# Scatters without a bound: rows that do not end their run go to spare rows

## Chip, cores and metric

The kernel runs on one core of a Trainium2 chip. The metric is the device time of one execution in microseconds, as the median of several runs.

## What is computed

Four graph layers in turn over 50,000 nodes with 128 features (float32) and 25,000 edges. The edges come sorted by their destination `dst`, which is drawn as 50,000 u^2, so the low nodes have long runs of edges and the high nodes few or none.

```
h = relu(layernorm(x)); x = x + L0(h)   # three rounds: attention over the edges of a node, then an MLP 128-512-128
h = relu(layernorm(x)); x = x + L1(h)   # graph attention, 4 heads, softmax over the edges of a node
h = relu(layernorm(x)); x = x + L2(h)   # h + mean of h[src] over the edges of a node, then a linear layer
h = relu(layernorm(x)); x = x + L3(h)   # mean of h[src], two hidden layers of 128, a linear layer
...
a = e / z[dst];  rst = segment_sum(v[src] * a, dst)          # inside L0
...
agg = segment_sum(x[src], dst);  deg = segment_sum(1, dst)   # inside L2 and L3
```

Only nodes with at least one edge have a value that depends on edges; all others depend on their own row alone.

## The kernel before

**Tiling.** The 25,000 edges are padded to 25,600: 50 chunks of 512 edges, each 4 tiles of 128 edges, one edge per partition. The padding edges have the destination 50,000, a row of no node. Node rows lie in HBM tables of 50,176 rows of 512 bytes (`NP`). Phases, one after the other: `setup` (weights, L150), `start_tables` (node values that depend on no edge, for every table, L319), `attention_rounds` (three rounds, L527), `layer_1` (L936), `layer_2` (L1279), `layer_3` (L1617).

**An edge chunk.** GpSimd (POOL) issues indirect DMAs, one per tile: it gathers the rows of `src` (4 DMAs, buffers `hs` or `gs`) and in the rounds and layer 1 also those of `dst` (4 more, `hd` or `gd`) into SBUF. VectorE (DVE), ScalarE (ACT) and TensorE (PE) compute on the chunk; sums, maxima and softmax over a run of equal `dst` are scans along the free axis (L682, L704, L709 in the rounds, L1713 in layer 3) with a carry from chunk to chunk. The value at the last edge of a run is the value of its node. POOL then scatters the 4 tiles of `new` rows into the table that the next round or layer gathers from (`scatter`, L604, L1017, L1370), or into the output (L1672).

**Which rows are written.** `setup` computes `not_last` (1 where the next edge has the same `dst`) and `end_idx = dst + not_last * 2**20` (L242 to L245). An edge that does not end its run so gets an index far beyond the table. The scatters carry the bound `NP - 1` and skip such rows without an error.

**Order of the work.** Each engine runs its own hand-written list of stages (`run_slots`): in slot s a stage with lag l works on chunk s - l. On POOL these are `(6, scatter), (0, gather)` in the rounds, `(7, scatter), (0, gather)` in layer 1, `(0, gather), (3, scatter)` in layer 2 and `(0, gather), (5, scatter)` in layer 3. So in every slot POOL issues 12 indirect DMAs (8 in layers 2 and 3), 4 of them scatters. A gather waits for its buffers and for the gather of two chunks before; a scatter of chunk c waits for `new` of c (from DVE) and for the landing of the scatter of c - 2; and DVE waits for that landing too before it writes the same `new` buffer. DVE's chunk starts with statistics of the gathered rows (`spread_1` in the rounds, `spread` in the layers, all recorded at the helper's L100), which wait for the gather to land. At the end of a round and of a layer POOL waits until all scatters have landed, and only then the next gathers start.

**Loads.** SyncE (SP) issues all plain DMAs. In `setup` it issues 47 small loads (L208) on one semaphore, and DVE and PE start when all have landed.

Of the kernel before, what the change touches and what calls it, by code (L numbers as in the profile page):

```python
# [5 lines left out]
F32 = mybir.dt.float32  # L6
I32 = mybir.dt.int32
# [5 lines left out]
P = 128  # L13
D = 128
# [8 lines left out]
UNIT = 2 * CHUNK  # L23
UNITS = NP // UNIT
HIDDEN = 4 * D
HC = HIDDEN // P
# [4 lines left out]
GAP = -(2.0 ** 100)  # L31
SKIP = 1 << 20
QK_SCALE = float(D) ** -0.5
# [116 lines left out]
def setup(nc, w, inp):  # L150

    with ExitStack() as ctx:
# [10 lines left out]
        alloc(nc, ctx, t, "c_row4", [1, CHUNK])  # L163
        alloc(nc, ctx, t, "dst_next", [P, EDGE_CHUNKS * TILES], I32)
        alloc(nc, ctx, t, "not_last", [P, EDGE_CHUNKS * TILES])
        alloc(nc, ctx, t, "ps_row", [1, CHUNK], F32, "psum")
# [25 lines left out]
            (w["src_idx"][:, :], inp["src_t"][:, :]), (w["dst_idx"][:, :], inp["dst_t"][:, :]),  # L192
            (t["dst_next"][:, :], inp["dst_next_t"][:, :]),
        ]
# [29 lines left out]
        def _(v):  # L224
# [3 lines left out]
            for h in range(HEADS):  # L228
                for m in (t["block_src"], t["block_dst"]):
# [11 lines left out]

            v.tensor_tensor(t["not_last"][:, :], w["dst_idx"][:, :], t["dst_next"][:, :], ALU.is_equal)  # L242
            v.drain()
            v.scalar_tensor_tensor(w["end_idx"][:, :], t["not_last"][:, :], float(SKIP), w["dst_idx"][:, :],
                                   ALU.mult, ALU.add)  # L245
            v.wait_ge(t["pe_out"], 1)
# [280 lines left out]
def attention_rounds(nc, w, tabs, edges_x):  # L527
# [5 lines left out]
    with ExitStack() as ctx:  # L533
# [46 lines left out]
        def _(pool):  # L580
            for rnd in range(ROUNDS):
# [16 lines left out]
                def scatter(c, m):  # L598
                    g, k = base + c, m % 2
                    pool.wait_ge(t["new_ready"], g + 1)  # L600
                    if c >= 2:
                        pool.wait_ge(scattered[k], (g - k) * (DMA * TILES // 2))
                    for j in tiles:
                        pool.indirect_dma_start(  # L604
                            out=tabs[rnd + 1][:, :], out_offset=AX(ap=tile(w["end_idx"], c * TILES + j, 1), axis=0),
                            in_=tile(new[k], j), in_offset=None, bounds_check=NP - 1,
                            oob_is_err=False).then_inc(scattered[k], DMA)

# [327 lines left out]
def layer_1(nc, w, x1_tab, x2_tab, edges_2, edges_2b, x3_tab, x3_own):  # L936

    with ExitStack() as ctx:
# [56 lines left out]
        def _(pool):  # L996
# [14 lines left out]
            def scatter(c, m):  # L1011
# [4 lines left out]
                for j in tiles:  # L1016
                    pool.indirect_dma_start(  # L1017
                        out=x2_tab[:, :], out_offset=AX(ap=tile(w["end_idx"], c * TILES + j, 1), axis=0),
                        in_=tile(new[k], j), in_offset=None, bounds_check=NP - 1, oob_is_err=False)\
                        .then_inc(scattered[k], DMA)  # L1020

# [257 lines left out]
def layer_2(nc, w, x2_tab, edges_2, edges_2b, x3_tab, edges_3, x3_own, out):  # L1279
# [3 lines left out]
    with ExitStack() as ctx:  # L1283
# [68 lines left out]
        def _(pool):  # L1352
# [11 lines left out]
            def scatter(c, m):  # L1364
# [4 lines left out]
                for j in tiles:  # L1369
                    pool.indirect_dma_start(  # L1370
                        out=x3_tab[:, :], out_offset=AX(ap=tile(w["end_idx"], c * TILES + j, 1), axis=0),
                        in_=tile(new[k], j), in_offset=None, bounds_check=NP - 1, oob_is_err=False)\
                        .then_inc(scattered[k], DMA)

# [242 lines left out]
def layer_3(nc, w, x3_tab, edges_3, out):  # L1617

    with ExitStack() as ctx:
# [34 lines left out]
        def _(pool):  # L1654
# [11 lines left out]
            def scatter(c, m):  # L1666
# [4 lines left out]
                for j in tiles:  # L1671
                    pool.indirect_dma_start(  # L1672
                        out=out[:, :], out_offset=AX(ap=tile(w["end_idx"], c * TILES + j, 1), axis=0),
                        in_=tile(new[k], j), in_offset=None, bounds_check=NP - 1, oob_is_err=False)\
                        .then_inc(scattered[k], DMA)

# [151 lines left out]
def bass_four_graph_layers(nc, inp, out):  # L1828
    with ExitStack() as ctx:
# [15 lines left out]
        tab_0, tab_1, tab_2, x1_tab, x2_tab, x3_tab, x3_own, edges_x, edges_2, edges_2b, edges_3 = (  # L1845
            dram(n, r) for n, r in (("h0_table", NP), ("h1_table", NP), ("h2_table", NP), ("x1_table", NP),
                                    ("x2_table", NP), ("x3_table", NP), ("x3_own", NP), ("edges_x", EP),
                                    ("edges_2", EP), ("edges_2b", EP), ("edges_3", EP)))
# [39 lines left out]
```

## Time and profile before

| | us |
|---|---|
| median of 3 runs | 5269.19 (5268.41 to 5274.34) |
| profiled execution, its own time | 5261.08 |
| its span, first to last instruction | 5259.3 |
| DVE busy | 4534.7 (86%) |
| PE busy | 3965.0 (75%) |
| POOL busy | 3948.7 (75%) |
| ACT busy | 3678.7 (70%) |

Busy time is an average over phases with different limits. A POOL record of an indirect DMA is the time in which its descriptors are made, not the time in which the data moves; between two such records the profile shows a gap of 0.30 us put down to "issue", which isn't counted as busy. The landing is told separately, from the end of the issue to the last data.

### The profile page before, as it was taken

What the parts mean: (1) busy time and instruction counts of PE and PEld (TensorE: products, weight loads), DVE (VectorE), ACT (ScalarE), POOL (GpSimd) and SP (SyncE); (2) the same over time, 40 slices, a digit from 0 to 9 for tenths busy, and PEclk for the clock granted to TensorE, in tenths of its full rate; (3) what the DMA queues carried; (4) which work ended last, traced back from release to release, by engine and by line L of the source; (5) the groups of instructions that cost most, each with busy time, mean ns of one, the idle gap of its engine ahead of it and who ended that gap; (6) DMA issues with size and microseconds to landing.
All of it is one profiled execution on the core that took longest, in us unless ns stands there. A gap on an engine that the chain in (4) does not pass through costs nothing. (4 is left out here: it accounts for less than half of the span.)

```text
span 5259.3 us, 63832 instructions
## 1 busy us (share of the span) xinstructions
PE 3965.0 (75%) x13484; PEld 2086.9 (40%) x13484; DVE 4534.7 (86%) x14999; ACT 3678.7 (70%) x7316; POOL 3948.7 (75%) x3508
## 2 busy tenths in 40 slices
PE   1111289999969999987999996776767599978887
PEld 1111144444424444433444443444444355545554
DVE  6999899999969999978999996988888799977665
ACT  2333288999969999987999997766666588853222
POOL 5989767777757777756777775777777677767777
PEclk6555599999989999998999998877777799988888
DMA  7999711111111111111222222444444566642222
GB/s 238 345 341 346 240 33 41 45 45 46 43 31 38 43 44 45 46 33 45 56 59 62 62 63 75 157 155 164 157 167 144 168 204 207 211 154 62 65 67 55
DMA packets 257699, 605.08 MB, mean 115 GB/s; under 512 B 73950, under 2 KB 79550, under 8 KB 257316
## 3 DMA queue, kind: packets, MB, share of 16 engines
q1 hardware_dynamic: 148516, 402.73, 21.7%
q0 software_dynamic: 108800, 198.28, 14.6%
q8 instruction: 114, 1.87, 0.1%
q14 instruction: 269, 2.20, 0.1%
HBM read 288.90 MB, written 336.59 MB: 119 GB/s over the span
## 5 line engine op out<-in xcount | busy, mean ns | idle before, releaser
L594 POOL DMA_INDIRECT rounds_hd<-h_table,all_dst_idx x600 | 654.4, 1091 | 182.8 <-issue 181.9
L594 POOL DMA_INDIRECT rounds_hs<-h_table,all_src_idx x600 | 618.3, 1031 | 193.9 <-issue 181.9
L908 PE MATMUL rounds_ps_hid<-rounds_n,all_w 128*128 128x512 f32 x1200 | 615.2, 616 | 16.3 <-ACT rounds_hid L820 12.5
L604 POOL DMA_INDIRECT h_table<-rounds_new,all_end_idx x400 | 426.2, 1065 | 218.0 <-issue 119.4
L918 PE MATMUL rounds_ps_y<-rounds_hid,all_w 128*128 128x512 f32 x1200 | 568.7, 597 | 0.1
L519 PE MATMUL start_ps_cnt<-all_ones_row,start_count 1*128 1x1 f32 x400 | 93.0, 350 | 480.6 <-DVE start_count L477 480.6
L407 POOL DMA_INDIRECT start_gx<-in_x,all_dst_idx x200 | 360.3, 1801 | 98.4 <-issue 53.4
L820 ACT ACTIVATE rounds_hid<-rounds_ps_hid,all_b 128x512 f32<-128x512 f32 x600 | 395.4, 686 | 27.9 <-PE rounds_ps_hid L908 13.0
L918 PEld LDWEIGHTS rounds_ps_y<-rounds_hid,all_w 128*128 128x128 f32 x1200 | 219.5, 190 | 304.8 <-issue 284.9
L604 POOL DMA_INDIRECT x_table<-rounds_new,all_end_idx x200 | 213.5, 1068 | 108.8 <-issue 60.3
L1370 POOL DMA_INDIRECT x_table<-layer_new,all_end_idx x200 | 222.0, 1110 | 90.5 <-issue 63.1
L908 PEld LDWEIGHTS rounds_ps_hid<-rounds_n,all_w 128*128 128x128 f32 x1200 | 207.5, 193 | 204.4 <-ACT rounds_hid L820 88.2
L1007 POOL DMA_INDIRECT gat_gs<-x_table,all_src_idx x200 | 235.6, 1178 | 69.4 <-issue 58.8
L1007 POOL DMA_INDIRECT gat_gd<-x_table,all_dst_idx x200 | 239.0, 1195 | 61.0 <-issue 60.7
L519 PEld LDWEIGHTS start_ps_cnt<-all_ones_row,start_count 1*128 1x128 f32 x400 | 88.8, 322 | 485.0 <-DVE start_count L477 485.0
L1017 POOL DMA_INDIRECT x_table<-gat_new,all_end_idx x200 | 218.0, 1090 | 70.8 <-issue 60.2
L1672 POOL DMA_INDIRECT out<-layer_new,all_end_idx x200 | 222.1, 1110 | 61.8 <-issue 58.2
L100 DVE BATCH_NORM_STATS2 rounds_st<-rounds_hs 128x6 f32<-128x128 f32 x600 | 130.8, 280 | 151.3 <-DMA rounds_hd<-h_table,all_dst_idx 151.0
L1662 POOL DMA_INDIRECT layer_gs<-x_table,all_src_idx x200 | 201.0, 1005 | 70.8 <-issue 52.7
L1360 POOL DMA_INDIRECT layer_gs<-x_table,all_src_idx x200 | 192.2, 961 | 67.1 <-issue 53.0
L506 ACT ACTIVATE start_h<-start_x,start_sh,start_rs 128x128 f32<-128x128 f32 x392 | 156.0, 480 | 114.3 <-DVE start_sh L128 114.3
L869 PE MATMUL rounds_ps_v<-rounds_sq_s,all_mean_op 128*128 128x512 f32 x300 | 179.1, 681 | 49.2 <-DVE rounds_ve L699 47.5
(292 smaller groups left out, 12957.2 us busy)
## 6 DMA issues: line engine op xcount, KB each, us to landing
layer_xe<-edges SPq DMA_DIRECT2D x100, 256.0 KB, 4.8
start_x<-in_x SPq DMA_DIRECT2D x49, 512.0 KB, 5.4
h_table<-start_h SPq DMA_DIRECT2D x49, 512.0 KB, 6.4
h_table<-start_a SPq DMA_DIRECT2D x49, 512.0 KB, 5.1
h_table<-start_b SPq DMA_DIRECT2D x49, 512.0 KB, 6.1
x_table<-start_q SPq DMA_DIRECT2D x49, 512.0 KB, 3.5
x_table<-start_p SPq DMA_DIRECT2D x49, 512.0 KB, 4.5
gat_x<-x_table SPq DMA_DIRECT2D x49, 512.0 KB, 5.0
```

The lines of the kernel that those rows point to most:

```text
L407: pool.indirect_dma_start(out=tile(gx[m % 3], j), out_offset=None, in_=inp["x"][:, :], in_offset=AX(ap=tile(w["dst_idx"], c * TILES + j, 1 ...
L594: pool.indirect_dma_start(out=tile(rows, j), out_offset=None, in_=tabs[rnd][:, :], in_offset=AX(ap=tile(idx, c * TILES + j, 1), axis=0)).t ...
L604: pool.indirect_dma_start(out=tabs[rnd + 1][:, :], out_offset=AX(ap=tile(w["end_idx"], c * TILES + j, 1), axis=0), in_=tile(new[k], j), in ...
L820: a.activation(tile(hid[m % 2], j, CHUNK), ps_hid[j % 2][:, :], ACT.Gelu, bias=w["b1"][:, j:j + 1]).then_inc(t["gelu_done"], 1)
L908: pe.matmul(ps_hid[j % 2][:, :], tile(w["w1"], j), n3[m % 2][:, :], start=True, stop=True)\
L918: last = pe.matmul(t["ps_y"][:, :], tile(w["w2"], j), tile(hid[m % 2], j, CHUNK), start=j == 0, stop=j == HC - 1)
L1007: pool.indirect_dma_start(out=tile(rows, j), out_offset=None, in_=x1_tab[:, :], in_offset=AX(ap=tile(idx, c * TILES + j, 1), axis=0)).then ...
L1017: pool.indirect_dma_start(out=x2_tab[:, :], out_offset=AX(ap=tile(w["end_idx"], c * TILES + j, 1), axis=0), in_=tile(new[k], j), in_offset ...
L1360: pool.indirect_dma_start(out=tile(gs[m % 3], j), out_offset=None, in_=x2_tab[:, :], in_offset=AX(ap=tile(w["src_idx"], c * TILES + j, 1), ...
L1370: pool.indirect_dma_start(out=x3_tab[:, :], out_offset=AX(ap=tile(w["end_idx"], c * TILES + j, 1), axis=0), in_=tile(new[k], j), in_offset ...
L1662: pool.indirect_dma_start(out=tile(gs[m % 3], j), out_offset=None, in_=x3_tab[:, :], in_offset=AX(ap=tile(w["src_idx"], c * TILES + j, 1), ...
L1672: pool.indirect_dma_start(out=out[:, :], out_offset=AX(ap=tile(w["end_idx"], c * TILES + j, 1), axis=0), in_=tile(new[k], j), in_offset=No ...
```

## The change

Each table that is scattered into, and the output, gets 1,024 further rows behind its 50,176 (`ROWS`). An array from the host gives every edge a row among these, so that the 1,024 edges of two neighbouring chunks all have different ones. `setup` loads it (one more load of 100 KB) and computes `end_idx = dst + not_last * (spare - dst)`, with two more DVE operations. The scatters lose their bound: each of their 128 rows is now written, to its node if it ends a run, else to its spare row, which nobody reads. The output is cut to 50,000 rows by the host as before.

```diff
@@ -22,6 +22,7 @@
+ROWS = NP + 2 * CHUNK
@@ -29,7 +30,6 @@
-SKIP = 1 << 20
@@ -161,8 +161,8 @@
-        alloc(nc, ctx, t, "dst_next", [P, EDGE_CHUNKS * TILES], I32)
-        alloc(nc, ctx, t, "not_last", [P, EDGE_CHUNKS * TILES])
+        alloc(nc, ctx, t, "dst_next spare", [P, EDGE_CHUNKS * TILES], I32)
+        alloc(nc, ctx, t, "not_last to_spare", [P, EDGE_CHUNKS * TILES])
@@ -190,7 +190,7 @@
-            (t["dst_next"][:, :], inp["dst_next_t"][:, :]),
+            (t["dst_next"][:, :], inp["dst_next_t"][:, :]), (t["spare"][:, :], inp["spare_t"][:, :]),
@@ -240,9 +240,11 @@
+            v.tensor_tensor(t["to_spare"][:, :], t["spare"][:, :], w["dst_idx"][:, :], ALU.subtract)
             v.drain()
-            v.scalar_tensor_tensor(w["end_idx"][:, :], t["not_last"][:, :], float(SKIP), w["dst_idx"][:, :],
-                                   ALU.mult, ALU.add)
+            v.tensor_tensor(t["to_spare"][:, :], t["to_spare"][:, :], t["not_last"][:, :], ALU.mult)
+            v.drain()
+            v.tensor_tensor(w["end_idx"][:, :], t["to_spare"][:, :], w["dst_idx"][:, :], ALU.add)
@@ -603,8 +605,7 @@
                         pool.indirect_dma_start(
                             out=tabs[rnd + 1][:, :], out_offset=AX(ap=tile(w["end_idx"], c * TILES + j, 1), axis=0),
-                            in_=tile(new[k], j), in_offset=None, bounds_check=NP - 1,
-                            oob_is_err=False).then_inc(scattered[k], DMA)
+                            in_=tile(new[k], j), in_offset=None).then_inc(scattered[k], DMA)
@@ -1016,8 +1017,7 @@
                     pool.indirect_dma_start(
                         out=x2_tab[:, :], out_offset=AX(ap=tile(w["end_idx"], c * TILES + j, 1), axis=0),
-                        in_=tile(new[k], j), in_offset=None, bounds_check=NP - 1, oob_is_err=False)\
-                        .then_inc(scattered[k], DMA)
+                        in_=tile(new[k], j), in_offset=None).then_inc(scattered[k], DMA)
...
@@ -1843,8 +1841,8 @@
-            dram(n, r) for n, r in (("h0_table", NP), ("h1_table", NP), ("h2_table", NP), ("x1_table", NP),
-                                    ("x2_table", NP), ("x3_table", NP), ("x3_own", NP), ("edges_x", EP),
+            dram(n, r) for n, r in (("h0_table", NP), ("h1_table", ROWS), ("h2_table", ROWS), ("x1_table", ROWS),
+                                    ("x2_table", ROWS), ("x3_table", ROWS), ("x3_own", NP), ("edges_x", EP),
@@ -1878,10 +1876,11 @@
+    arrays["spare_t"] = tiles(np.tile(np.arange(NP, NP + 2 * CHUNK, dtype=dst.dtype), EDGE_CHUNKS // 2))
     arrays["dst_ext"] = np.concatenate([np.full(1, -1, dst.dtype), ext[:EP]])
     inp = {n: nc.dram_tensor(f"in_{n}", a.shape, mybir.dt.from_np(a.dtype), kind="ExternalInput").ap()
            for n, a in arrays.items()}
-    out = nc.dram_tensor("out_0", (NP, D), F32, kind="ExternalOutput").ap()
+    out = nc.dram_tensor("out_0", (ROWS, D), F32, kind="ExternalOutput").ap()
```

## Rows read from the trace of the kernel before

**Rows 1.** Stretches of round 2, layers 1, 2, 3: us, busy by engine, clock, DMA share, GB/s
```profile
1572.00:2360.00 788.00, 723.70 (x1988) 319.59 (x1986) 701.65 (x2108) 716.27 (x1265) 588.48 (x548) 0.99 0.16 41
3314.00:4118.00 804.00, 561.03 (x2068) 336.01 (x2067) 696.42 (x2253) 529.11 (x1243) 629.73 (x540) 0.78 0.48 158
4157.00:4689.00 532.00, 487.00 (x2522) 309.78 (x2520) 503.56 (x2382) 468.83 (x1049) 394.67 (x380) 1.00 0.66 203
4736.00:5245.00 509.00, 420.05 (x1823) 275.27 (x1821) 355.35 (x1445) 136.91 (x284) 395.76 (x372) 0.84 0.23 64
```

**Rows 2.** Waits in 1700 to 2200 us (round 2): total, times, longest
```profile
DVE rounds_st L100 <- DMA rounds_hd<-h_table,all_dst_idx: 26.9, 29, 2.4
```

**Rows 3.** The scatters of the rounds, L604: ns min/median/max
```profile
L604 POOLq MOVE  x600: 29/29/29, 700.0 to 3226.1; - x150
L604 POOL DMA_INDIRECT h_table<-rounds_new,all_end_idx x400: 980/1002/1502, 700.8 to 2363.9; - x134
DMA to landing us min/median/max: 2.1/2.2/3.7
```

**Rows 4.** The gathers of the rounds, L594, the same columns
```profile
L594 POOL DMA_INDIRECT rounds_hd<-h_table,all_dst_idx x600: 940/944/1942, 626.5 to 3163.9; - x150
```

**Rows 5.** Timeline of POOL, round 2: start us, duration us
```profile
1572.82 1.14 POOL L604 DMA_INDIRECT h_table<-rounds_new,all_end_idx  x1 [15.26 <-DVE rounds_new L726]
...
1902.97 1.30 POOL L604 DMA_INDIRECT h_table<-rounds_new,all_end_idx  x1 [0.30 <-issue]
...
1908.45 1.94 POOL L594 DMA_INDIRECT rounds_hs<-h_table,all_src_idx  x1 [0.31 <-issue]
...
1920.40 1.02 POOL L604 DMA_INDIRECT h_table<-rounds_new,all_end_idx  x1 [0.30 <-issue]
...
1936.47 1.30 POOL L604 DMA_INDIRECT h_table<-rounds_new,all_end_idx  x1 [0.30 <-issue]
...
1942.03 0.98 POOL L594 DMA_INDIRECT rounds_hs<-h_table,all_src_idx  x1 [0.30 <-issue]
...
1948.33 1.48 POOL L594 DMA_INDIRECT rounds_hd<-h_table,all_dst_idx  x1 [0.30 <-issue]
...
1952.62 1.29 POOL L604 DMA_INDIRECT h_table<-rounds_new,all_end_idx  x1 [0.30 <-issue]
...
2360.09 0.98 POOL L604 DMA_INDIRECT h_table<-rounds_new,all_end_idx  x1 [3.30 <-DVE rounds_new L726]
```

**Rows 6.** Timeline of DVE beside it
```profile
1908.34 1.26 DVE L709 TENSOR_TENSOR_SCAN rounds_u<-rounds_d,rounds_u,rounds_ve 128x512 f32<-128x512 f32 x1
...
1937.79 0.87 DVE L100 BATCH_NORM_STATS2 rounds_st<-rounds_hs 128x6 f32<-128x128 f32 x4 [0.58 <-DMA rounds_hd<-h_table,all_dst_idx]
...
1941.98 1.30 DVE L709 TENSOR_TENSOR_SCAN rounds_u<-rounds_d,rounds_u,rounds_ve 128x512 f32<-128x512 f32 x1
...
1947.78 1.28 DVE L682 TENSOR_TENSOR_SCAN rounds_mg<-rounds_att,rounds_mg,all_run_gap 128x512 f32<-128x512 f32 x1
```

**Rows 7.** Timeline of POOL, last chunk of layer 3 (padding edges alone)
```profile
5249.51 0.98 POOL L1672 DMA_INDIRECT out<-layer_new,all_end_idx  x1 [0.30 <-issue]
```

**Rows 8.** DMA queue of the indirect DMAs: packets, MB, share of 16 engines
```profile
q0 software_dynamic: 108800, 198.28, 14.6%
```

**Rows 9.** Timeline of POOL, a chunk of layer 3
```profile
5013.40 1.67 POOL L1672 DMA_INDIRECT out<-layer_new,all_end_idx  x1 [0.30 <-issue]
```

**Rows 10.** Timeline of DVE beside it
```profile
5010.75 0.87 DVE L100 BATCH_NORM_STATS2 layer_st<-layer_gs 128x6 f32<-128x128 f32 x4 [1.34 <-DMA layer_gs<-x_table,all_src_idx]
...
5013.03 1.25 DVE L1713 TENSOR_TENSOR_SCAN layer_sum<-layer_same,layer_sum,layer_sT 128x512 f32<-128x512 f32 x1
```

**Rows 11.** Timeline of SP's queue in setup
```profile
22.09 0.43 SPq L208 DMA_DIRECT2D all_l_b<-in_L_gnn_b_fc  x1
```

**Rows 12.** Timeline of DVE in setup
```profile
30.51 0.37 DVE L244 SCALAR_TENSOR_TENSOR all_end_idx<-setup_not_last,all_dst_idx 128x200 int32<-128x200 f32 x1
32.27 0.16 DVE L247 COPY all_bqkv<-setup_ps_a 128x3 f32<-128x3 f32 x1 [1.39 <-PE setup_ps_b L289]
```

More of the change, by code:

```diff
@@ L1371, in scatter @@
                         out=x3_tab[:, :], out_offset=AX(ap=tile(w["end_idx"], c * TILES + j, 1), axis=0),
-                        in_=tile(new[k], j), in_offset=None, bounds_check=NP - 1, oob_is_err=False)\
-                        .then_inc(scattered[k], DMA)
+                        in_=tile(new[k], j), in_offset=None).then_inc(scattered[k], DMA)
             run_slots(pool, EDGE_CHUNKS, EDGE_CHUNKS, [
@@ L1673, in scatter @@
                         out=out[:, :], out_offset=AX(ap=tile(w["end_idx"], c * TILES + j, 1), axis=0),
-                        in_=tile(new[k], j), in_offset=None, bounds_check=NP - 1, oob_is_err=False)\
-                        .then_inc(scattered[k], DMA)
+                        in_=tile(new[k], j), in_offset=None).then_inc(scattered[k], DMA)
             run_slots(pool, EDGE_CHUNKS, EDGE_CHUNKS, [
```

## The prediction

> **What bounds the kernel now.** I read the busy time by stretch first. In no edge phase does one engine stand at its limit: in round 2 DVE is busy 89% and POOL 75%, in layer 1 87% and 78%, in layer 2 95% and 74%, in layer 3 70% and 78% [rows 1]. But POOL's share leaves something out: each of its indirect DMAs is followed by 0.30 us of "issue" in which it waits for no one [rows 5]. A chunk of the rounds has 12 such DMAs. Without any hindrance it takes 4 x 1.00 us for the scatters (their median [rows 3]), 8 x 0.945 for the gathers (median [rows 4]) and 12 x 0.30, which is 15.2 us. Between 1700 and 2200 us POOL has no other idle time than "issue", and DVE waits for a gather 29 times, 26.9 us in all, in about 30 chunks [rows 2]. So POOL comes last in the rounds, with DVE less than 1 us behind it.
>
> The next thing to see is how long a chunk really takes, from its first scatter to that of the next chunk. The chunk of 1936.47 takes 16.15 us, that of 1902.97 takes 17.43 [rows 5]. I measured all chunks of the three rounds in this way (those of round 2 run from the first to the last row of [rows 5], 50 chunks). Of the first 44 of each round most take 16.1 to 16.2, and 10, 13 and 6, so 29 of 132, take 17.0 or more, 17.46 in the mean: 1.32 more than the short ones, 38 us in all.
>
> Both lengths come from DVE's scans. In the short chunk the sixth gather starts at 1948.33, 0.55 us after the scan L682 has started (1947.78, 1.28 long), and takes 1.48 instead of 0.94 [rows 5, 6]: it is held until the scan is over. In the long chunk the first gather starts at 1908.45, 0.11 us after the scan L709, and takes 1.94, a full us more [rows 5, 6]. In the short chunk the same gather starts only 0.05 us after that scan (1942.03 against 1941.98) and takes 0.98: not held. So 0.06 us decides over 1.3 us. Since DVE starts each chunk when the last gather has landed (1937.79, after a wait of 0.58 [rows 6]), the two engines keep the same phase from chunk to chunk.
>
> The Trainium skill names the mechanism (SBUF — State Buffer, "Who interferes with whom"): an instruction of VectorE with two inputs in SBUF contends with one of GpSimd that reads SBUF, and the one that starts first holds the shared port. The rows agree for the gathers that start inside a scan.
>
> **The change, part by part.**
>
> *The bound goes.* The trace has no scatter without a bound. The nearest rows: a scatter with it takes 980 ns at least and 1002 in the median [rows 3], a gather without it 940 and 944 [rows 4]. So the scatter after the change costs between 0 and 0.06 us less. Two things can make that difference, the bound or the direction. For the bound: the scatter carries a register move that no gather has (29 ns, 600 times for 600 scatters [rows 3]). And the cost doesn't hang on what is skipped: in the last chunk of a layer all 128 rows are skipped, and the scatter still takes 0.98 [rows 7]. So it is a fixed piece of work for each instruction, as a check on a list of indices would be, and rows that are now written cost POOL no more than skipped ones. I see nothing that would make the scatter longer. I take 0.04 us (the difference of the minima) and keep 0 and 0.06 as ends. The move itself is worth nothing: the gap before a scatter is 0.30 as before a gather [rows 5], so it lies behind the DMA before it.
>
> The Trainium skill says of a DMA from GpSimd that two cores share it, one writing the read descriptors and the other the write descriptors (GPSIMD Engine Reference, "When to use GPSIMD"). 
>
> *What 4 x 0.04 = 0.16 us for each chunk is worth.* Rounds, short chunks: the sixth gather would start 0.16 earlier, 0.39 after the scan's start, be held until the same moment, and the chunk ends as before. Worth 0. Rounds, long chunks: the first gather would start at about 1908.29 instead of 1908.45, ahead of the scan at 1908.34. Each long chunk that so turns short is worth 1.32. Not all of the 29 will turn, since other orders of the two engines may arise. I take two in three, 19 chunks: -25 us, with 0 and -38 as ends. Layer 1: POOL is the fuller of the two once its gaps are counted, and the holds fall in changing places, so half of 0.16 for each of 50 chunks: -4 (0 to -8). Layer 2: DVE is busy 95% there [rows 1] and hides the saving: 0. If POOL were the bound there too, it would be -8. Layer 3: the fourth scatter starts at 5013.40 inside the scan L1713 (5013.03, 1.25 long) and takes 1.67 instead of 0.98 [rows 9, 10]. What the three before it save goes into the hold, and only its own 0.04 remains: 43 x 0.04 = -2 (to -7 if all of it remained). The ends of layers 1 and 3, where scatters follow each other alone, and the last scatters of the rounds: 7 + 7 + 3 chunks x 0.16 = -3.
>
> *Spare rows are written.* 8,125 of the 25,600 rows of one pass don't end their run (counted from the input's `dst`), in six passes 48,750. The queue confirms that they move nothing today: 3,400 indirect DMAs of 128 rows of 512 bytes would be 222.8 MB, and it moved 198.28 [rows 8], 24.5 less. The change so adds 25 MB, an eighth, to a queue that takes 14.6% of the engines' time: 1.8% more of it, where the DMA share of the edge phases is 0.16 to 0.66 [rows 1]. It is hidden by the chunk's own 10 to 16 us: a scatter lands after 2.2 us in the median, 3.7 at most [rows 3], and POOL needs it two chunks later. DVE waits for it in layer 3, where it has 30% to spare. On the path lies only the last landing of each of the six passes, today of a chunk whose rows are all skipped. I give it 0.1 us each, +0.6, and as the upper end 1.5 each (the span between median and maximum), +9.
>
> *Setup.* One more load: SP issues a load in 0.43 us plus a gap of 0.05 [rows 11], and all wait for the last, so +0.5. Two more DVE operations like L244, 0.37 each [rows 12]: 0.74 plus two short drains, ahead of a wait for PE of 1.39 us [rows 12], so hidden. Were that wait gone, they would cost +0.9.
>
> **The sum.** -25 - 4 - 2 - 3 + 0.6 + 0.5 = -33 us. Against the profiled execution's own time of 5261.1 us (span 5259.3) this gives 5228. The median of the runs lies 8.1 us above that execution, so the forecast for the median is 5269.2 - 33 = 5236 us, 0.6% faster.
>
> **The rivals.**
>
> *The direction makes the 0.04, not the bound.* For it: the one pair of operations in the trace differs in both, and I have no third. Against it: the extra move, and the flat 0.98 of a scatter that writes nothing. Then POOL saves nothing, and only +1 (to +10) remains: 5270, range 5262 to 5279. No measurable difference.
>
> *More than the forecast.* If all 29 long chunks go and the saving isn't absorbed (132 + 50 + 50 chunks x 0.16 = 37 us), the time is 5269 - 75 = 5194. Against it: the holds of the short chunks, which absorb it.
>
> *The phase slips the wrong way: slower.* Place: the rounds' first gather against the scans L704 and L709. Today 103 of 132 chunks start it in a gap of 0.05 us. If the earlier start lands it inside a scan and it loses the port to the next one, a short chunk becomes a long one, +1.32 each. Leaving the 25 of the forecast out, the rest of the sum is -8; from 14 more long chunks than now the kernel is slower by over 0.2%, with 40 more it is 5269 - 8 + 53 = 5314, with all 103 it is 5397. For it: the margin is 0.06 us wide and the change moves it by 0.16. Against it: earlier means ahead of the scan L709, and the scan before it, L704, ends just then, so the gather would be held for 0.1 us at most.
>
> *The extra writes slow the landings.* At 9 us at most it is inside the second case.
>
> **How the numbers follow.** Chances: forecast (5215 to 5258) 0.45; direction, no change 0.27; more than the forecast (5190 to 5215) 0.08; phase slips the wrong way (5280 and up) 0.20. A measurement of this kernel tells 0.2%, 10.5 us, from no change. Faster by more: 0.45 + 0.08 = 0.53; within: 0.27; slower: 0.20. The range goes from 5200, below which I leave 0.05, to 5284, above which I leave 0.15. The forecast's own range is 5215 to 5258.
>
> **What would show it.** The scatters' minimum in L604, L1017, L1370 and L1672 falls from 980 to about 940 ns and the median from 1002 to about 960, with no MOVE (step one; at 980 the second case holds). Short chunks of the rounds still take 16.1 us, and fewer than 29 of 132 take 17 or more; if short ones have become 16.0 the hold doesn't absorb. Layer 2 keeps its length, layer 3 loses about 3 us. The indirect queue moves 222 to 223 MB, and landings stay near 2.2 us. The start of the first gather moves by 0.5 us. The prediction fails if the scatter's length doesn't change, or if the long chunks become more.

## The result and the profile after

The kernel after takes 5224.32 us (median of 4 runs, 5222.07 to 5227.1), the kernel before beside it 5270.57 (4 runs, 5268.41 to 5274.34). The ratio is 0.9912, with a 95% interval of 0.9895 to 0.9929: 46 us or 0.9% faster, 12 us below the forecast of 5236. The profiled execution took 5227.1 us (span 5225.1), 34 us less than that of before.

The same four stretches of the kernel after (us, busy time of PE, PEld, DVE, ACT and POOL, clock, DMA share, GB/s) answer to [rows 1]:

```profile
1568.00:2356.00 788.00, 724.43 (x1989) 320.36 (x1987) 700.58 (x2108) 715.71 (x1265) 586.85 (x552) 0.99 0.16 47
3290.00:4094.00 804.00, 561.26 (x2068) 334.98 (x2068) 696.61 (x2253) 529.23 (x1244) 628.39 (x542) 0.77 0.48 163
4132.00:4664.00 532.00, 487.46 (x2522) 310.54 (x2522) 503.48 (x2385) 469.37 (x1049) 400.15 (x380) 1.00 0.66 210
4710.00:5219.00 509.00, 411.54 (x1827) 269.52 (x1825) 355.90 (x1447) 137.25 (x284) 391.72 (x376) 0.86 0.24 72
```

They look like those of before: POOL loses 16 ns in each scatter and starts the next chunk sooner, so its share stays. The time must be looked for in the lengths of chunks and layers. Next the indirect DMAs of the rounds, scatters and then gathers, against [rows 3, 4], and the layers' scatters (ns min/median/max, first and last start):

```profile
L606 POOL DMA_INDIRECT h_table<-rounds_new,all_end_idx x400: 965/984/1448, 703.4 to 2354.0; - x134
L606 POOL DMA_INDIRECT x_table<-rounds_new,all_end_idx x200: 965/1001/1404, 2436.0 to 3205.5; - x100
DMA to landing us min/median/max: 2.2/2.3/4.3
L596 POOL DMA_INDIRECT rounds_hs<-h_table,all_src_idx x600: 940/958/1996, 624.9 to 3137.0; - x150
L596 POOL DMA_INDIRECT rounds_hd<-h_table,all_dst_idx x600: 940/944/1942, 629.9 to 3142.0; - x150
L1018 POOL DMA_INDIRECT x_table<-gat_new,all_end_idx x200: 965/984/2661, 3290.3 to 4096.4; - x100
L1370 POOL DMA_INDIRECT x_table<-layer_new,all_end_idx x200: 965/987/1714, 4132.6 to 4668.2; - x100
L1671 POOL DMA_INDIRECT out<-layer_new,all_end_idx x200: 965/984/1920, 4710.2 to 5215.2; - x100
```

The moves are gone, and a scatter takes 965 ns at least instead of 980, 984 to 987 in the median instead of 1002: 15 to 18 ns less, not 40. Only in round 3 (the second line) the median stays at 1001, while the minimum falls there too. It is still 25 ns longer than a gather. The queue moved what the prediction said, against [rows 8] (packets, MB, share of the 16 engines), and a landing takes 0.1 us longer than in [rows 3]:

```profile
q0 software_dynamic: 108800, 223.04, 14.7%
```

Setup did as forecast, against [rows 11, 12]. First SP's load, one of now 48, then DVE (start, duration, idle time before):

```profile
21.61 0.43 SPq L208 DMA_DIRECT2D all_l_b<-in_L_gnn_b_fc  x1
```

```profile
30.51 0.36 DVE L243 TENSOR_TENSOR setup_to_spare<-setup_spare,all_dst_idx 128x200 f32<-128x200 int32 x1
30.94 0.37 DVE L245 TENSOR_TENSOR setup_to_spare<-setup_to_spare,setup_not_last 128x200 f32<-128x200 f32 x1
31.39 0.37 DVE L247 TENSOR_TENSOR all_end_idx<-setup_to_spare,all_dst_idx 128x200 int32<-128x200 f32 x1
32.43 0.16 DVE L249 COPY all_bqkv<-setup_ps_a 128x3 f32<-128x3 f32 x1 [0.68 <-PE setup_ps_b L291]
```

The wait for PE shrank from 1.39 to 0.68 us: the two added operations lie inside it, all but 0.16 us, by which the copy behind them starts later (32.43 against 32.27).

**Two chunks side by side.** POOL of the kernel after in round 2, a long chunk and the short one behind it (start, duration):

```profile
1931.32 1.27 POOL L606 DMA_INDIRECT h_table<-rounds_new,all_end_idx  x1 [0.30 <-issue]
...
1935.46 0.97 POOL L606 DMA_INDIRECT h_table<-rounds_new,all_end_idx  x1 [0.30 <-issue]
1936.73 1.97 POOL L596 DMA_INDIRECT rounds_hs<-h_table,all_src_idx  x1 [0.30 <-issue]
...
1948.70 1.00 POOL L606 DMA_INDIRECT h_table<-rounds_new,all_end_idx  x1 [0.30 <-issue]
...
1952.58 1.32 POOL L606 DMA_INDIRECT h_table<-rounds_new,all_end_idx  x1 [0.30 <-issue]
1954.19 0.98 POOL L596 DMA_INDIRECT rounds_hs<-h_table,all_src_idx  x1 [0.30 <-issue]
...
1960.49 1.56 POOL L596 DMA_INDIRECT rounds_hd<-h_table,all_dst_idx  x1 [0.30 <-issue]
...
1964.85 1.27 POOL L606 DMA_INDIRECT h_table<-rounds_new,all_end_idx  x1 [0.30 <-issue]
```

And DVE beside it:

```profile
1932.46 0.87 DVE L100 BATCH_NORM_STATS2 rounds_st<-rounds_hs 128x6 f32<-128x128 f32 x4 [0.40 <-DMA rounds_hd<-h_table,all_dst_idx]
...
1935.45 1.28 DVE L705 TENSOR_TENSOR_SCAN rounds_z<-rounds_d,rounds_z 128x512 f32<-128x512 f32 x1
1936.65 1.26 DVE L710 TENSOR_TENSOR_SCAN rounds_u<-rounds_d,rounds_u,rounds_ve 128x512 f32<-128x512 f32 x1
...
1949.96 0.88 DVE L100 BATCH_NORM_STATS2 rounds_st<-rounds_hs 128x6 f32<-128x128 f32 x4 [2.04 <-DMA rounds_hd<-h_table,all_dst_idx]
...
1952.35 0.69 DVE L719 TENSOR_TENSOR rounds_n<-rounds_r,rounds_rc 128x512 f32<-128x512 f32 x1
1952.96 1.28 DVE L705 TENSOR_TENSOR_SCAN rounds_z<-rounds_d,rounds_z 128x512 f32<-128x512 f32 x1
1954.16 1.29 DVE L710 TENSOR_TENSOR_SCAN rounds_u<-rounds_d,rounds_u,rounds_ve 128x512 f32<-128x512 f32 x1
...
1960.01 1.28 DVE L683 TENSOR_TENSOR_SCAN rounds_mg<-rounds_att,rounds_mg,all_run_gap 128x512 f32<-128x512 f32 x1
```

The chunk of 1931.32 takes 17.38 us, that of 1948.70 takes 16.15. In the long one the first gather starts 0.08 us into the scan L710 (L709 before) and takes 1.97; in the short one it starts 0.03 us into it and takes 0.98. This is the picture of [rows 5, 6], down to the sixth gather, which is held in both kernels (1.56 here). The scans hang on DVE's start, the scatters on POOL's: measured from DVE's statistics the gather of 1954.19 - 1949.96 = 4.23 us isn't held, that of 1936.73 - 1932.46 = 4.27 is.

Which of the two it will be is settled one DMA earlier, at the chunk's fourth scatter and the scan L705. In the short chunk this scatter starts 0.38 us ahead of the scan (1952.58 against 1952.96), inside the operation L719, is itself held and takes 1.32; in the long one it starts 0.01 us behind it (1935.46 against 1935.45) and takes 0.97. A scatter that starts early is held until about the start of the scan and then runs beside it, so the gather behind it starts 4.23 us after the statistics; one that starts with the scan isn't held, and the gather comes too late. This holds throughout: in the seven profiles of this order of work (below) 8 of the 558 chunks are long whose fourth scatter starts 0.05 to 0.50 us ahead of the scan, and all of the 123 where it starts between 0.02 us ahead and 0.07 us behind. The experiments below show how the bound acts on this.

The waits of DVE in round 2 (1700 to 2200 us) are still those of [rows 2], 31 times instead of 29:

```profile
DVE rounds_st L100 <- DMA rounds_hd<-h_table,all_dst_idx: 25.5, 31, 2.5
```

**Round 3 is another matter.** Waits of DVE between 2500 and 3100 us, first of the kernel before, then of the kernel after (total, times, longest):

```profile
DVE rounds_st L100 <- DMA rounds_hd<-h_table,all_dst_idx: 6.7, 7, 1.8
```

```profile
DVE rounds_mg L683 <- issue: 1.3, 3, 0.4
DVE rounds_n L719 <- issue: 0.9, 2, 0.4
DVE rounds_d L688 <- issue: 0.9, 2, 0.4
```

In round 3 DVE has one operation more in each chunk (L654, 0.68 us). The kernel before still waited for a gather 7 times there. The kernel after never does: DVE sets the pace, no gather is held by the second scan, and 0 of 44 chunks are long instead of 6, with 21 of them at exactly 16.00 us.

### The profile page after: what moved, and what is told of

Read it like the earlier page. It is cut to its first block and busy times, and to the rows that moved or that the text cites. A ratio compares the mean times of both kernels' runs of the same rounds, so it can differ in the third digit from the quotient of the medians.

```text
span 5225.1 us, 62636 instructions
## 1 busy us (share of the span) xinstructions
PE 3960.0 (76%) x13484; PEld 2088.0 (40%) x13484; DVE 4528.5 (87%) x15001; ACT 3677.4 (70%) x7316; POOL 3923.5 (75%) x3508
## 3 DMA queue, kind: packets, MB, share of 16 engines
q0 software_dynamic: 108800, 223.04, 14.7%
## 5 line engine op out<-in xcount | busy, mean ns | idle before, releaser
L606 POOL DMA_INDIRECT h_table<-rounds_new,all_end_idx x400 | 419.8, 1050 | 214.3 <-issue 118.3
L606 POOL DMA_INDIRECT x_table<-rounds_new,all_end_idx x200 | 206.5, 1033 | 105.6 <-issue 59.1
L100 DVE BATCH_NORM_STATS2 rounds_st<-rounds_hs 128x6 f32<-128x128 f32 x600 | 130.4, 280 | 128.4 <-DMA rounds_hd<-h_table,all_dst_idx 128.3
L683 DVE TENSOR_TENSOR_SCAN rounds_mg<-rounds_att,rounds_mg,all_run_gap 128x512 f32<-128x512 f32 x150 | 192.6, 1284 | 15.2 <-issue 1.8
```

The costliest lines, as they stand in the source:

```text
L606: pool.indirect_dma_start(out=tabs[rnd + 1][:, :], out_offset=AX(ap=tile(w["end_idx"], c * TILES + j, 1), axis=0), in_=tile(new[k], j), in ...
L683: v.tensor_tensor_scan(mg[k][:, :], att[k][:, 0:CHUNK], w["run_gap"][:, bass.ds(c * CHUNK, CHUNK)], mg[1 - k][:, CHUNK - 1:CHUNK], ALU.max ...
```

## The experiments

Ratios are against runs of the kernel before on the same chip, whose medians were 5270.94, 5266.71, 5265.33 and 5273.6 us in the four groups of runs. All are edits of the kernel after unless said otherwise.

**The bound back, the writes kept.** All four scatter sites, with the larger tables:

```diff
-                            in_=tile(new[k], j), in_offset=None).then_inc(scattered[k], DMA)
+                            in_=tile(new[k], j), in_offset=None, bounds_check=ROWS - 1, oob_is_err=False).then_inc(scattered[k], DMA)
```

> The changed kernel with the bound put back on all 1,200 scatters (the bound is the last spare row, so nothing is skipped and all spare rows are still written). If the bound is what made a scatter longer, the minimum goes back from 965 to 980 ns and the time back to that of the kernel before, 5268 to 5280 us, with what the 25 MB of extra writes and the longer setup (3 us) cost on top. The rival is that the gain comes from something else that changed (index values, table sizes, a shift in phase from the setup): then the scatters keep 965 ns or the time stays within 10 us of 5224.

Measured 5278.68 us, ratio 1.0014 (1.0004 to 1.0023). Its scatters:

```profile
L606 POOLq MOVE  x600: 29/29/29, 703.6 to 3240.7; - x150
L606 POOL DMA_INDIRECT h_table<-rounds_new,all_end_idx x400: 980/1002/1410, 704.4 to 2378.5; - x134
```

The bound alone takes back all of the gain and brings back the move and the 980 ns. The long chunks are 18, 15 and 5. The cause is the bound, and the rival that the direction makes all of the price is out; 25 ns between a scatter and a gather are left. These scatters skip nothing and take as long as those of the kernel before, which skipped rows.

**A bound on the gathers too.** The rounds' gathers and those of the layers get `bounds_check=NP - 1, oob_is_err=False`; the scatters stay without.

> The changed kernel with a bound on the 2,000 gathers of the rounds and of layers 1 to 3 (none is out of bounds). If a bound costs the same on any indirect DMA, the gathers' minimum rises from 940 to about 955 ns, a chunk of the rounds and of layer 1 gets 8 x 0.015 = 0.12 us longer, and with the holds the whole is 20 to 50 us slower than 5224 (5244 to 5274). The rival, that only a scatter pays for its bound: 940 ns and 5224 us.

Measured 5346.9 us, 1.0145 (1.0126 to 1.0164):

```profile
L606 POOL DMA_INDIRECT h_table<-rounds_new,all_end_idx x400: 963/986/1444, 704.4 to 2410.1; - x134
L596 POOL DMA_INDIRECT rounds_hs<-h_table,all_src_idx x600: 992/1038/1981, 625.5 to 3229.0; - x150
L596 POOL DMA_INDIRECT rounds_hd<-h_table,all_dst_idx x600: 992/999/2003, 630.7 to 3234.7; - x150
```

On a gather the bound costs 52 ns, from 940 to 992, not the 15 that were expected from the scatter, and the time lies far above the expected 5244 to 5274. With the bound scatter and gather stand at 980 and 992, without it at 965 and 940. So the pair of the kernel before, a bounded scatter and an unbounded gather, misled: of its 40 ns, 15 are the bound's on a scatter, and 25 lie between an unbounded scatter and an unbounded gather. Direction has no price of its own: with the bound it is the gather that is 12 ns longer. The eight gathers of a chunk cost 0.42 us more, and the median chunk of a round goes from 16.0 or 16.1 us to between 16.7 and 16.9, with 51 long ones: here POOL's added work is paid more than in full, 0.77 us a chunk (2245.1 us for the 132 chunks, against 2143.8 in the mean of the two profiles of the unaltered kernel after, below).

**The bound in the rounds alone.** The first edit at L606 only.

> The changed kernel with the bound put back on the 600 scatters of the three rounds alone. By the profiles the bound's removal gave 26 of 34 us in the rounds and 8 to 12 in the layers. If the parts add, this kernel stands at 5278 - 12 = 5266, with layers 1 to 3 as in the changed kernel. If it stands below 5250, the layers gave more than the profiles show.

Measured 5260.6 us, 0.9991 (0.9982 to 1.0001). By the ratios the bound costs 0.79% in the rounds (0.9991 - 0.9912, 42 us; 48 against the second group of runs of the kernel after, below) and 0.23% in the layers (1.0014 - 0.9991, 12 us, with an interval of 5 to 19).

**The rows skipped again.** `ROWS = NP`, and `bounds_check=NP - 1` on all scatters, so that the rest of the change (setup, indices) stands alone:

> The changed kernel with its tables back at NP rows and the scatters bounded by NP - 1, so that rows of edges that do not end their run are dropped as in the kernel before, while the setup and the index arithmetic stay those of the changed kernel. Against the kernel of the first batch that kept a bound and still wrote the spare rows (5278.7 us, 1.0014 of before) it differs in the writes of the spare rows alone. Theory: the extra writes hold nobody on the path, and the two agree within 3 us (ratio 1.001, 5271 to 5280). Rival: the writes are what lies behind the 7 us by which that kernel was slower than before, and without them the time is that of before (ratio 0.9995 to 1.0000). In the trace the bytes of the main queue fall from 223 to about 198 MB, and the landing of a scatter from 2.3 to 2.2 us.

Measured 5266.74 us, 1.0008 (0.9998 to 1.0017). Its queue and its landings:

```profile
q0 software_dynamic: 108800, 198.28, 14.2%
```

```profile
DMA to landing us min/median/max: 2.1/2.2/3.9
```

The 25 MB are gone and the landing is back at 2.2 us, and the time is 0.06% (3 us) less than with the writes. The two intervals overlap: the writes cost 3 us by the ratios, nothing or up to 10 us would fit as well, and that they cost anything isn't shown.

**Both kernels once more, unaltered.** The kernel after:

> The changed kernel itself, unaltered, beside the other two on the same chip, as their reference. 5224 us, ratio 0.991 to 0.992; long chunks 10, 11 and 0 by round if these counts belong to the program, other counts with the same time if they belong to the execution.

Measured 5212.79 us (4 runs), 0.9899 (0.9883 to 0.9914). Its waits in round 2 (1700 to 2200 us), against 25.5 us in the first profile of the same kernel:

```profile
DVE rounds_st L100 <- DMA rounds_hd<-h_table,all_dst_idx: 19.6, 31, 2.3
```

And the kernel before:

> The kernel before, unaltered, for a second profile of it: how many long chunks it has in another execution. The three profiled kernels that keep a bound on the rounds' scatters in the same order of work had 38, 33 and 30 of 132, the kernel before 29; the changed kernel had 21 in one profile and 8 in another. Theory: the bound sets how often the first gather falls into the second scan, and the count only scatters with the execution, so 25 to 40 here, sums of 44 chunks of 718 to 736 us, ratio 0.999 to 1.001. Rival: the count belongs to the execution so much that 29 and 21 don't differ, and this profile shows fewer than 22.

Measured 5274.42 us, 0.9998 (0.9987 to 1.001). With this there are seven profiles in one order of work, and the count of long chunks (17.0 us or more among the first 44 of each round) can be set against how far it varies by itself. The sums are of these 3 x 44 chunks, and of each layer from its first scatter to that of its last chunk; the row of the bound in the rounds alone has its layers unbounded:

| scatters of the rounds | long chunks by round | rounds, us | layers 1, 2, 3, us |
|---|---|---|---|
| bound: before | 10, 13, 6 | 2175.6 | 804.1, 532.2, 509.6 |
| bound: before again | 14, 16, 4 | 2180.7 | 806.1, 533.2, 511.2 |
| bound: bound back | 18, 15, 5 | 2183.7 | 807.2, 533.4, 505.9 |
| bound: rows skipped again | 13, 16, 4 | 2180.9 | 806.9, 534.4, 509.0 |
| bound: in the rounds alone | 12, 14, 4 | 2177.7 | 803.1, 532.1, 504.8 |
| none: after | 10, 11, 0 | 2152.4 | 802.1, 531.8, 501.2 |
| none: after again | 3, 5, 0 | 2135.2 | 802.7, 531.9, 503.6 |

Bounded kernels have 29 to 38 long chunks, the unbounded 21 and 8. In rounds 1 and 2 one program varies from execution to execution by a dozen long chunks, some 17 us; round 3 of the kernel after repeats to 0.1 us (707.8 both times), since DVE paces it. The two sets don't overlap, but the first pair of profiles, 29 and 21, showed less than half of the difference.

The same profiles show how 16 ns turn a chunk. Where the DMAs on the way take their usual time, the fourth scatter starts 5.44 us after the start of the chunk before's last gather with the bound, and 5.39 us after it without (medians, the same in all profiles of each kind): three scatters lie between. DVE's statistics start when that gather has landed, 2.38 us after its start or later, and the scan L704 or L705 starts 3.0 us after them. So the sooner the gather lands, the later is the fourth scatter against the scan. Counted over such chunks (the gather under 1.00 us, the first scatter 1.20 to 1.35), from the first row of DVE's L100 behind the gather:

| from the last gather's start to the statistics | with the bound: long of all | without: long of all |
|---|---|---|
| up to 2.42 us | 37 of 39 | 21 of 28 |
| 2.43 to 2.47 us | 71 of 71 | 0 of 40 |
| 2.48 us | 17 of 22 | 0 of 8 |
| 2.49 us and more | 13 of 297 | 0 of 57 |

The border moves by 0.05 us, which is what three scatters save, and the chunks in between turn from long to short. How early a gather lands varies within one execution by more than this, and that is the likely source of the spread in one program's count, though no run varies it by itself.

**The aggregation between the scans.** DVE's list in the rounds; if the hold in the second scan is the cost, half a microsecond of other work ahead of that scan should take the gather out of it:

```diff
-                (None, v.drain), (3, norm_3), (2, sum_e), (2, sum_ve), (0, moments_1), (None, v.drain),
+                (None, v.drain), (3, norm_3), (2, sum_e), (0, moments_1), (2, sum_ve), (None, v.drain),
```

> The changed kernel with one DVE stage of the rounds moved: the aggregation of the statistics stands between the two scans (sum of e, sum of v e) instead of behind them. The first gather of a chunk then starts while an instruction with one SBUF input runs. If the long chunks (17.4 us, 10 and 11 of 44 in rounds 1 and 2) come from this gather losing to the second scan, they go, 21 x 1.35 = 28 us: about 5196. The rival, that long chunks come from other collisions which only move: 5224 within 10 us.

Measured 5211.0 us, 0.9888 (0.9873 to 0.9904), with 2, 1 and 0 long chunks and sums of 713.4, 713.3 and 706.8. The long chunks vanish, as the theory has it; but a short one takes 16.13 now, because the second to fourth gather are held a little instead (1.23, 1.17 and 1.09 us in the chunk of 1947.19). And the gain over the kernel after is not shown: the three sums are 2133.5 us, those of the second profile of the kernel after 2135.2, and the intervals of the ratios overlap. The move cures the long chunks and pays for it in the short ones; the expected 5196 us weren't reached.

**The maximum later.** Aimed at the sixth gather, which the scan of the maximum (L683) holds in most chunks of rounds 1 and 2 (over 1.2 us in 69 of 88, and in 82 of 88 in the second profile of the kernel after):

```diff
-                (1, max_before), (4, new_rows), (0, add_bias), (None, v.drain), (1, above_max)]
+                (4, new_rows), (1, max_before), (0, add_bias), (None, v.drain), (1, above_max)]
```

> The changed kernel with the running-maximum scan of the rounds put behind the addition of the new rows instead of ahead of it, 0.6 us later. If the sixth gather of a short chunk is held by this scan (1.48 instead of 0.94 us), it now starts before the scan and the next gather is held for 0.15 us at most: 0.4 us less for each chunk of rounds 1 and 2, in which POOL comes last, 5224 - 35 = 5189. Round 3 has one DVE operation more and should stay at 16.0 us a chunk. The rival: DVE sets 16 us by itself and the hold is harmless: 5224, with 16.0 us a chunk.

Measured 5199.28 us, 0.986 (0.9845 to 0.9876), sums 700.9, 701.9, 718.2. DVE's waits in round 2:

```profile
DVE rounds_new L727 <- issue: 5.1, 32, 0.2
DVE rounds_d L688 <- issue: 0.4, 1, 0.4
```

The wait for the gather has gone: in rounds 1 and 2 DVE paces at 15.87 us a chunk. Round 3 was expected to stay at 16.0 us and doesn't: with the added operation the new order is the worse one there (median 16.28, four chunks of 16.99 to 17.01, 718.2 against 707.8).

**Both moves together, after and before.**

> The changed kernel with both DVE stages of the rounds moved (the aggregation between the scans, the running maximum behind the new rows). If the two holds are separate, their gains add where the first still has something to remove: in rounds 1 and 2 no long chunks and 15.9 us a chunk, in round 3 the 16.2 of the later maximum, together 5190 to 5200, about as the later maximum alone (5199). If they act through one another, the time lies outside that.

> The kernel before, with its bound and skipped rows, and both DVE stages moved. If half of the change's gain in the rounds came from chunks that slip into or out of a hold, then with these holds moved away the bound is worth only its 4 x 0.016 us for each chunk where POOL comes last, and what the layers gave: this kernel is then 15 to 25 us slower than the changed kernel with the same two moves. The rival: the bound costs the same 46 us in any order of DVE.

Measured 5287.91 us, 1.0045 (1.0028 to 1.0062), and 5291.61 us, 1.0051 (1.0034 to 1.0068). Two moves that each gain lose together. POOL of the kernel after with both, one chunk of round 2:

```profile
1953.61 1.08 POOL L606 DMA_INDIRECT h_table<-rounds_new,all_end_idx  x1 [0.30 <-issue]
1954.99 0.98 POOL L596 DMA_INDIRECT rounds_hs<-h_table,all_src_idx  x1 [0.30 <-issue]
1956.28 1.23 POOL L596 DMA_INDIRECT rounds_hs<-h_table,all_src_idx  x1 [0.31 <-issue]
1957.81 1.17 POOL L596 DMA_INDIRECT rounds_hs<-h_table,all_src_idx  x1 [0.30 <-issue]
1959.29 1.09 POOL L596 DMA_INDIRECT rounds_hs<-h_table,all_src_idx  x1 [0.30 <-issue]
1960.68 0.94 POOL L596 DMA_INDIRECT rounds_hd<-h_table,all_dst_idx  x1 [0.30 <-issue]
1961.93 1.40 POOL L596 DMA_INDIRECT rounds_hd<-h_table,all_dst_idx  x1 [0.30 <-issue]
```

Two gathers are now held in nearly every chunk, the second (over 1.2 us in 124 of 132) and the sixth (in 122), and the third and fourth a little; the median chunk takes 16.65 us. The expectation added the two gains; the phases don't add. And here the bound is worth only 4 us (the difference of the two medians; anything from nothing to 16 would fit the intervals), against 46 to 53 in the other order, and not the 15 to 25 that were expected: its price depends on the phase. By one profile of each, the 132 chunks of the rounds are even 10 us longer without the bound (2214.7 against 2204.3), and the three layers 14 us shorter.

**An order for each round.** The maximum later in rounds 1 and 2, the aggregation between the scans in round 3:

```diff
+                if rnd < ROUNDS - 1:
+                    stages[18], stages[19] = stages[19], stages[18]
+                else:
+                    stages[9], stages[10] = stages[10], stages[9]
```

> The changed kernel with the order that was best for each round: the later maximum in rounds 1 and 2 (701 and 702 us for 44 chunks, against 721 and 723), the aggregation between the scans in round 3 (707 against 708). If the phases are those of their round alone, the sum is 5224 - 20 - 21 - 1 = 5182 us, faster than all so far. The rival: a round takes its phase from the one before, and it ends near 5199.

Measured 5187.03 us, 0.9849 (0.9832 to 0.9865), sums 700.8, 701.8 and 706.7: the fastest version, 1.5% below the kernel before, and below the kernel after by 0.50 to 0.63% by the ratios, 26 to 33 us.

**The same with the bound back.**

> The order by round that gave 5187 us (the aggregation's step on the maximum later in rounds 1 and 2, the aggregation between the scans in round 3), with the bound back on all scatters. Theory: in rounds 1 and 2 VectorE never waits for the sixth gather in this order, so a scatter that is 15 to 18 ns longer is taken from POOL's slack: rounds 1 and 2 keep their sums (701 and 702 us over 44 chunks), round 3 loses about 7, the layers about 12, and the time is 5200 to 5210. Rival: POOL paces the rounds in this order too, and the bound costs its 40 or so, 5228 to 5233. Third: the longer scatter shifts a gather into a scan again and a stretch of long chunks comes back, more than 5240.

Measured 5207.36 us, 0.9887 (0.9872 to 0.9902), sums 707.5, 706.4 and 708.1, with 6, 6 and 1 long chunks. Here the bound costs 20 us (8 to 32 by the intervals), 13 of them in the rounds by the profiles, against 42 in the rounds in the order of the change. Its size is as expected, its place is not: rounds 1 and 2 were to keep their sums and lost 6.7 and 4.6, round 3 was to lose 7 and lost 1.4, and the layers were to lose 12 and lost 1 (802.2, 533.8 and 506.3 us). DVE waits for a gather again, though seldom:

```profile
DVE rounds_st L100 <- DMA rounds_hd<-h_table,all_dst_idx: 5.1, 5, 1.3
```

## Why the prediction was right, and where it was not

**What bounds the kernel.** Right for rounds 1 and 2. For round 3 too much was said: once the scatters are 16 ns shorter DVE is last there.

**The price of the bound: the step that was mis-sized.** The prediction took 0.04 us a scatter, with 0 and 0.06 as ends. It is 0.015 to 0.018. The flat 0.98 us of a scatter that skips all its rows [rows 7] told rightly that the cost is fixed and that written rows cost POOL nothing more. That all of the 0.04 was the bound's was the wrong half: 0.025 of it stays between a scatter and a gather when neither has a bound, and the one pair of rows [rows 3, 4] couldn't split them.
**What it is worth in the long chunks.** Right in which two operations collide and in which way the change moves them, and over several profiles in size: bounded kernels have 33 long chunks in the mean of five ((29 + 34 + 38 + 33 + 30) / 5), unbounded 14.5, so 18 turn short where 19 were forecast, about -24 us at 1.3 each. Two things in the reasoning were off, and so the nearness of 18 to 19 is in part luck; two in three was a guess. The price is less than half of that assumed. And the gather doesn't escape by starting ahead of the scan L709, as the prediction had it: in most short chunks of rounds 1 and 2 of the kernel after it still starts 0.03 to 0.05 us behind the scan's start. It escapes because the fourth scatter starts early enough to be held by the operation ahead of the scan L704; for this 0.05 us was enough in the chunks whose gather landed 2.43 to 2.47 us after its start. Of the first pair of profiles alone one would have said 8.

**The short chunks.** Forecast: worth 0, since the sixth gather absorbs it. In fact those under 16.5 us went from 16.14 to 16.08 us in the mean, and the chunks of 16.5 to 17.0 us from 13 to 4 in a profile, and together that is the next-largest term. The rounds lost 36 us in all (mean of five bounded, 2179.7, less mean of two unbounded, 2143.8), of which the long chunks make 24 and the rest, 12 us, comes from these two. The hold does end with the scan, but the scan hangs on DVE's start, and that hangs on the last gather landing in a loop that POOL closes; an absorbed saving comes back as an earlier start of the next chunk's scans. This is argued from the rows, not isolated by a run.

**The layers.** Layer 1 was to lose 4 us and a share of the tails and lost 4.0 (mean of four bounded less mean of its four unbounded profiles: the two of after, the bound in the rounds alone, and the order by round with 800.6, 532.3 and 508.6 us). By the same means layer 2, which was to keep its length, lost 1.3: DVE hides it. Layer 3 was to lose 2 and its tail and lost 4.4; the fourth scatter is held in 28 of 43 chunks as it was in 29 [rows 9, 10]. The three together are 10 us, where the bound's ratios gave 12. The lengths of layer 3 scatter by as much as its loss (501.2 to 508.6 without the bound, 505.9 to 511.2 with it); with the profiles of the other orders of the rounds added, six with the bound and seven without, the losses are 3.7, 1.5 and 3.7 us.

**Writes and setup.** Forecast +1.1 with +9 as an end. The landings are 0.1 us longer; the writes cost 3 us by the ratios, and nothing as well as 10 would fit the intervals. The first gather of the start tables begins at 46.5 to 48.8 us with the new setup, and at 46.1 and 48.0 without it: no difference that these profiles can tell. The kernels with the bound kept and all else changed are 0.08% and 0.14% slower than before (4 and 7 us; only the second is clear of no change), which no single row explains; it stays open.

**The sum.** -36 in the rounds (44 chunks of each) and -10 in the layers make -46, and the medians fell by 46 and 53 us; the sum is built from both profiles of the kernel after, whose rounds alone differ by 17 us. The forecast had -33, with a bound priced too high, short chunks priced at nothing and layer 3 too low. The errors went in opposite directions, and that is part of why it was so near.

**The rivals.** "The direction makes it all" is out by the first two experiments. "More than the forecast" came in part: one of its two grounds, a saving in the short chunks that isn't absorbed, makes 12 us, and the second group of runs of the kernel after, at 5212.79 us, lies in its range of 5190 to 5215, beside a kernel before of 5265.33. "The phase slips the wrong way" didn't come with this change. Both moves together show how much phase can cost, 64 us more than the change itself by DVE's order alone, and in that order the rounds without the bound were the slower ones by one profile of each.

## What to carry over

When two engines run in a loop and hold each other at a shared port, price an edit by what it does to their phase: look for the start times at which a hold begins, and how far the edit moves them. Sixteen nanoseconds in each scatter were worth 46 us in one order of work and 4 in another, where the intervals leave room for nothing, and moves that gain apart can lose together, so try the combination. Follow a hold back to the operation at which it is settled: here the late gather was the sign, and the scatter ahead of it, against the scan before, the cause. And take a second profile before you count events in one: the same program had 21 long chunks and then 8.

## What the runs showed of the hardware

- A bound on an indirect DMA of 128 rows costs POOL 15 to 18 ns on a scatter (965 to 980 at least, 984 to 1002 in the median) and 52 ns on a gather (940 to 992); without it a scatter takes 25 ns longer than a gather, with it 12 ns less.
- The cost doesn't hang on the rows that are skipped. A skipped row saves bytes (198.28 against 223.04 MB) but no packets (108,800 in both) and no time of POOL.
- An indirect DMA that starts well into a scan of DVE with inputs in SBUF is held until the scan ends, and finishes about 0.8 us later (1.97 instead of 0.98 us). At the edge hundredths of a microsecond decide. In the seven profiles of one order of work the first gather starts up to 0.12 us into the scan L709 or L710 744 times: at 0.04 us into it or less none of 196 is held, at 0.05 us 9 of 383, at 0.06 us 40 of 53, at 0.07 us and more all 112.
- The Trainium skill says that the one that starts first gets the shared port (SBUF — State Buffer, "Who interferes with whom"). For the late gathers the rows agree. The early ones start after the scan too, by up to 0.06 us in their records, and are not held; nor is the scan, but for 0.04 us: it takes 1.30 us in the median beside them and 1.26 beside a held one.
